# Attention over token rows on 8 cores: late key blocks multiplied only with the query groups that see them

## The chip, the cores and the metric

The kernel runs on all 8 cores of one Trainium2 chip. The metric is the device time in microseconds (us) of the slowest core. The profile shows one execution, on the slowest of its cores (core 7).

## What is computed

The reference takes x of 2 x 1024 x 256 and applies three layers with residuals. The middle one matters here: causal attention with 16 heads of 128 over 1024 tokens of width 256, for each of 2 batches.

```
q, k, v = h @ wq + bq, h @ wk + bk, h @ wv + bv        # per head, q and k with rotary positions
scores = where(causal, q @ k.T / sqrt(128), min)
out = softmax(scores) @ v ;  return out @ wo + bo
```

Ahead of it stands a gated convolution layer, behind it a mixture of 4 experts. A query sees only keys at its own position or before.

## The kernel before

**Shares.** Four cores share a batch (`CORES_PER_BATCH` 4). The 1024 tokens are 8 key blocks of 128 (`KB` 8). Of each block a core owns 32 queries (`OWN` 32), so it has 256 query rows (`ROWS`): row group g, rows 32g to 32g+31, holds its queries of block g. Group g therefore sees key blocks 0 to g. Groups 0 to 3 (rows 0 to 127) are the early queries, with scores over 512 keys ("short"); groups 4 to 7 (rows 128 to 255) are the late ones, with scores over 1024 keys ("long").

**Pairs.** Attention runs over 8 pairs of heads (`PAIRS`). The steps of a pair p are named as in `PAIR_AT` (L135):
- proj (6 per pair, L936): rotary queries and keys; ScalarE, GpSimd and VectorE turn and split them (L837, L803, L882, L889, L845, L893);
- S (4 per pair, L957): scores into `ps_long` or `ps_short`; max (L899), exp (L851), recip (L903) and norm (L807) make probabilities;
- T (6 per pair, L971): four transposes of 128x128 each into `ps_t`; ScalarE rounds them (p_hi, L858) into the high part, VectorE takes the rest (p_lo, L907) into the low part. Blocks 0 to 3 go into `both` (all 256 query rows for each head), blocks 4 to 7 into `late` (only the 128 late rows for each head);
- U (k = 0 and 1, for the two halves of the token width, L987): the probabilities of both heads times the token rows (`tok`), 8 key blocks, into one bank of the ring `ps_ring`, seen as 2 heads x 256 queries; u_hi and u_lo (L862, L911) split the result;
- V (L998) multiplies it with the value weights, W (L1006) with the output weights.

**Precision.** Every operand of these products is held as a high and a low part in the type float32r, and a product is three products: `WHOLE` (L50) is high-high, high-low, low-high. The transposes, the products of `keep_warm` (L1233) and the gate's logits (L1284) are float32 instead. A float32 product that is no transpose stands in the profile as two instructions, a float32r product as one.

**A step U.** It has 8 blocks x 3 products = 24 products. For block b of 0 to 3 the moving operand has 2 heads x (256 - 32b) query rows: 512, 448, 384 and 320 columns, since groups below b don't see the block. For b of 4 to 7 it has 2 x 128 = 256 columns in every block. Each product has its own stationary operand, a 128x128 tile of token rows, and loads it: the profile has as many weight loads (PEld) as products (PE). The step ends with one signal, `u_done`. There are 8 pairs x 2 = 16 steps U.

**Order.** `common_order` (L169) sorts all steps by the numbers written out in the tables `CONV_AT`, `PAIR_AT` and `SPLIT_AT`; each engine issues its share in that order. Nothing in the program computes it from the lengths of instructions. Before U TensorE waits for the ring's bank (`ring_free`) and for all six p_lo of the pair; before T for the p_lo before and for the normalized probabilities.

Of the kernel before, what the change touches and what calls it, by code (L numbers as in the profile page):

```python
# [21 lines left out]
P = 128  # L22
# [14 lines left out]
KB = SEQ // P  # L37
OWN = P // CORES_PER_BATCH
ROWS = KB * OWN
# [13 lines left out]
def heat(nc, sh, step, at):  # L53

    for _ in range(HEAT.get(step, 0)):
        nc.tensor.matmul(at, sh.ident[:], sh.ident[:], start=True, stop=True)
# [15 lines left out]
def wait(eng, sem, value):  # L72

    if value > 0:
        eng.wait_ge(sem, value)
# [618 lines left out]
def piece(i):  # L694

    return ((0, 0), (1, 0), (0, 1), (0, 2), (1, 1), (1, 2))[i]


def attention(nc, sh, ctx, room):

    def sb(name, shape, dt=F32):
        return room.enter_context(nc.sbuf_tensor("b_" + name, shape, dt))
# [15 lines left out]
    both = [[sb(f"both_{part}{i}", [P, KB // 2, 2, ROWS], F32R) for part in "hl"] for i in range(2)]  # L718
    late = [[sb(f"late_{part}{i}", [P, KB // 2, 2, P], F32R) for part in "hl"] for i in range(2)]
# [20 lines left out]
    def ring(op, k, p):  # L740
        return ps_ring[:, RING_OPS.index((op, k, p)) % RING, :]

    def ring_free(eng, op, k, p):

        n = RING_OPS.index((op, k, p)) - RING
        if n < 0:

            last = 2 * IB
            eng.wait_ge(*((sh.silu_done, last - 1), (sh.gate_out, last - 1), (sh.silu_done, last))[n])
        else:  # L750
            before, i, of = RING_OPS[n]
            if before == "proj":
                eng.wait_ge(r_lo, 6 * of + i + 1)
            elif before == "U":
                eng.wait_ge(u_lo, 2 * of + i + 1)
            else:
                eng.wait_ge(o_lo, 2 * of + 2)

    def width(r):
        return ROWS if r == 2 else HALF  # L760
# [160 lines left out]
    def tensor(pe):  # L921
        def step(op, k, p):
            if op == "proj":
                j, r = piece(k)
                ring_free(pe, op, k, p)
                heat(nc, sh, (op, k, p), ring(op, k, p)[:, 0:P])
                pe.wait_ge(weights.qk_lo, 2 * p + j + 1)
                if p + j == 0:

                    pe.wait_ge(*(sh.own_l_done, HALVES) if r == 2 else (sh.h1_l, 2 * (r + 1)))  # L930
                out = ring(op, k, p)[:, 0:width(r)]
                cols = slice(0, ROWS) if r == 2 else slice(r * HALF, (r + 1) * HALF)
                rows = sh.own if r == 2 else sh.h1
                for n, (a, b) in enumerate(WHOLE):
                    for c in range(DC):
                        ins = nc.tensor.matmul(out, weights.qk[p % 2][a][:, j, DC * int(r < 2) + c, :], rows[b][:, c, cols],  # L936
                                               start=(n + c == 0), stop=(n == 2 and c == DC - 1))
                ins.then_inc(proj_done, 1)
            elif op == "S":
                j, short = k // 2, k % 2  # L940

                if p == 0 and k < 2:

                    if k == 0:
                        pe.wait_ge(sh.own_f_done, HALVES)
                        pe.wait_ge(sh.h1_f, 2 * DC * HALVES)
                    else:
                        pe.wait_ge(sh.tok_lo, 2 * HALVES - 1)
                wait(pe, exp_done, 4 * p + k - 1)
                ps = (ps_long, ps_short)[short]  # L950
                heat(nc, sh, (op, k, p), ps[:, 0:P])
                pe.wait_ge(r_lo, 6 * p + (4, 6)[j])
                q = slice(0, P) if short else slice(P, ROWS)
                for half in range(1 if short else HALVES):
                    cols = slice(half * HALF, (half + 1) * HALF)
                    for n, (a, b) in enumerate(WHOLE):
                        ins = nc.tensor.matmul(ps[:, cols], query[j][a][:, q], keys[j][b][:, cols], start=(n == 0), stop=(n == 2))  # L957
                ins.then_inc(s_done, 1)
            elif op == "T":
                j, c = k // 3, k % 3  # L960
                if p + k == 0:
                    pe.wait_ge(sh.gate_out, 2 * IB)
                wait(pe, p_lo, 6 * p + k)
                heat(nc, sh, (op, k, p), ps_t[:, 0:P])
                pe.wait_ge(long_normed, 2 * p + j + 1)
                if c:
                    pe.wait_ge(short_normed, 2 * p + j + 1)
                blocks = range(KB // 2, KB) if c == 0 else range(2 * c - 2, 2 * c)
                parts = [(0, b) for b in blocks] if c == 0 else [(short, b) for b in blocks for short in (1, 0)]
                for at, (short, b) in enumerate(parts):  # L970
                    ins = nc.tensor.transpose(ps_t[:, at * P:(at + 1) * P], prob[j][short][:, b * P:(b + 1) * P],  # L971
                                              sh.ident[:])
                ins.then_inc(t_done, 1)
            elif op == "U":


                ring_free(pe, op, k, p)
                heat(nc, sh, (op, k, p), ring(op, k, p)[:, 0:P])
                if p == 0:
                    pe.wait_ge(sh.tok_lo, 2 * HALVES)  # L980
                pe.wait_ge(p_lo, 6 * p + 6)
                out = ring(op, k, p).rearrange("p (j q) -> p j q", j=2)
                for b in range(KB):
                    first = b * OWN if b < KB // 2 else P
                    for n, (x, y) in enumerate(WHOLE):
                        probs = both[p % 2][y][:, b, :, first:ROWS] if b < KB // 2 else late[p % 2][y][:, b - KB // 2]
                        ins = nc.tensor.matmul(out[:, :, first:ROWS], sh.tok[x][:, b, k * P:(k + 1) * P], probs,  # L987
                                               start=(b + n == 0), stop=(b == KB - 1 and n == 2))
                ins.then_inc(u_done, 1)
            elif op == "V":  # L990
                pe.wait_ge(u_lo, 2 * p + 2)
                pe.wait_ge(weights.vo_lo, 2 * p + k + 1)
                if k == 0:
                    ring_free(pe, op, k, p)
                rows = slice(k * ROWS, (k + 1) * ROWS)
                for n, (a, b) in enumerate(WHOLE):
                    for c in range(DC):
                        ins = nc.tensor.matmul(ring(op, 0, p)[:, rows], weights.vo(p)[a][:, k, c, :], mixed[b][:, c, rows],  # L998
                                               start=(n + c == 0), stop=(n == 2 and c == DC - 1))
                ins.then_inc(v_done, 1)  # L1000
            elif op == "W":
                pe.wait_ge(o_lo, 2 * p + k + 1)
                wo = [part[:, k, DC:DC + 2, :].rearrange("p c n -> p (c n)") for part in weights.vo(p)]
                for r in range(RT):
                    for n, (a, b) in enumerate(WHOLE):
                        ins = nc.tensor.matmul(ps_w[:, r, :], value[a][:, k, r * P:(r + 1) * P], wo[b],  # L1006
                                               start=(p + k + r + n == 0),
                                               stop=(p == PAIRS - 1 and k == 1 and r == RT - 1 and n == 2))
                ins.then_inc(w_done, 1)

        return step
# [410 lines left out]
```

## Time and profile before

| | us |
|---|---|
| median of 3 runs | 309.63 (309.0 to 309.8) |
| the profiled execution | 309.19 |
| its span on core 7, first to last instruction | 307.4 |
| spans of the eight cores | 304.6 to 307.4 |
| TensorE busy (PE) / loading weights (PEld) | 279.5 / 242.3 |
| VectorE / ScalarE / GpSimd busy | 228.7 / 198.0 / 193.6 |

The 1.8 us between the span and the profiled execution's time lie around the program's instructions. Matmuls overlap, so the mean duration of one is longer than the time from its start to the start of the next; the pace of a stream is read from starts. The convolution layer takes the first 75 us or so, the pairs of heads run until 284 us, and the experts fill the rest.

### The profile page before, as it was taken

Reading aid. Unit: us, or ns where it says so; the run is one execution under the profiler, and the core shown is the slowest. Engines: PE = TensorE matmul, PEld = TensorE weight load, DVE = VectorE, ACT = ScalarE, POOL = GpSimd, SP = SyncE. Lnnn points to the kernel's source line nnn. Section 1 sums busy time; section 2 is a strip of 40 time slices with the busy share of each in tenths; the row PEclk is TensorE's granted clock in tenths of the full one; section 3 lists DMA queues with packets and bytes.
Section 4 is the critical chain, followed back from the end, with each engine's and each line's share of the span. In section 5 each row is a group of like instructions: output and inputs, shape, how many; then the busy total and the mean of one; then the engine's idle time right before and its main releaser. Section 6 shows DMA issues by size and latency. Waiting matters only on the chain.

```text
span 307.4 us, 4710 instructions; the slowest of 8 cores (304.6 to 307.4 us)
## 1 busy us (share of the span) xinstructions
PE 279.5 (91%) x1688; PEld 242.3 (79%) x1688; DVE 228.7 (74%) x481; ACT 198.0 (64%) x374; POOL 193.6 (63%) x204
## 2 busy tenths in 40 slices
PE   8987998876767999999999999999999989888996
PEld 7865797864545788889889888888988979777995
DVE  2796497797999688877878887887888885422685
ACT  1466748438797678778787787787877774321160
POOL 1055878724987478479559748849746786875321
PEclk9997999799998999999999999999999999999999
DMA  5990000010040101001200400300120104021001
GB/s 132 301 310 12 0 2 1 0 68 3 0 136 1 68 2 68 0 2 69 70 0 3 136 0 2 136 0 3 49 91 0 69 0 139 0 70 68 2 0 34
DMA packets 7390, 15.77 MB, mean 51 GB/s; under 512 B 1860, under 2 KB 3912, under 8 KB 7240
## 3 DMA queue, kind: packets, MB, share of 16 engines
q1 hardware_dynamic: 7368, 15.48, 15.5%
q8 instruction: 13, 0.21, 0.2%
q14 instruction: 9, 0.07, 0.1%
HBM read 15.22 MB, written 0.26 MB: 50 GB/s over the span
## 4 chain that ended last, share of the span: by engine, by line
PE 65%; DVE 14%; ACT 13%; POOL 4%; issue 3%; DVEq 0%; ACTq 0%; POOLq 0%
PE b_ps_ring L987 18%; PE b_ps_ring L936 14%; PE b_ps_t L971 6%; ACT b_swp L837 6%; PE b_ps_long L957 5%; DVE a_ps_in L540 4%; PE b_ps_ring L998 3%; PE a_ps_out L596 3%; PE b_ps_w L1006 3%; PE a_ps_in L661 3%; PE b_ps_short L957 3%; POOL b_swp L803 2%; PE a_ps_out L675 2%; DVE b_ps_ring L889 1%; PE c_ps_h L1233 1%
## 5 line engine op out<-in xcount | busy, mean ns | idle before, releaser
L837 ACT ACTIVATE b_swp<-b_ps_ring,bias 64x512 f32<-64x512 f32 (+1 forms) x96 | 58.9, 614 | 11.8 <-PE b_ps_ring L936 9.7
L803 POOL TENSOR_TENSOR b_swp<-b_swp,rope 128x512 f32<-128x512 f32 x32 | 41.3, 1290 | 35.4 <-ACT b_swp L837 34.9
L882 DVE SCALAR_TENSOR_TENSOR b_ps_ring<-b_ps_ring,bias,rope 128x512 f32<-128x512 f32 x32 | 24.1, 755 | 11.9 <-ACT b_swp L837 11.8
L889 DVE TENSOR_TENSOR b_ps_ring<-b_ps_ring,b_swp 128x512 f32<-128x512 f32 (+1 forms) x48 | 29.2, 609 | 2.4 <-POOL b_swp L803 1.3
L971 PE MATMUL b_ps_t<-ident,b_prob_long 128*128 128x128 f32 x128 | 25.9, 278 | 2.0 <-DVE b_both_l L907 1.4
L224 POOL TENSOR_TENSOR qk_l<-raw_qk,qk_h 128x512 fp32r<-128x512 f32 x20 | 26.2, 1312 | 0.5
L936 PE MATMUL b_ps_ring<-h_h,qk_h 128*128 128x512 f32 x64 | 22.8, 437 | 3.7 <-DVE b_k_l L893 2.5
L233 POOL TENSOR_TENSOR vo_l<-raw_vo,vo_h 128x512 fp32r<-128x512 f32 x20 | 25.7, 1289 | 0.4
L858 ACT ACTIVATE b_both_h<-b_ps_t 128x512 fp32r<-128x512 f32 (+1 forms) x32 | 17.5, 546 | 12.4 <-PE b_ps_t L971 12.3
L845 ACT ACTIVATE b_k_h<-b_ps_ring 128x512 fp32r<-128x512 f32 x32 | 19.1, 601 | 9.3 <-DVE b_ps_ring L889 9.2
L987 PE MATMUL b_ps_ring<-b_both_h,tok_h 128*128 128x512 f32 (+1 forms) x64 | 23.4, 365 | 1.7 <-DVE b_both_l L907 1.7
L907 DVE TENSOR_TENSOR b_both_l<-b_ps_t,b_both_h 128x512 fp32r<-128x512 f32 (+1 forms) x32 | 19.8, 620 | 6.3 <-ACT b_both_h L858 6.1
L893 DVE TENSOR_TENSOR b_k_l<-b_ps_ring,b_k_h 128x512 fp32r<-128x512 f32 x32 | 21.8, 683 | 3.5 <-ACT b_k_h L845 3.3
L987 PE MATMUL b_ps_ring<-b_both_l,tok_h 128*128 128x512 f32 (+1 forms) x64 | 22.6, 352 | 0.0
L987 PE MATMUL b_ps_ring<-b_both_h,tok_l 128*128 128x512 f32 (+1 forms) x64 | 22.5, 352 | 0.0
L899 DVE CUSTOM_DVE_ANT_0 b_ps_long<-b_ps_long,mask 128x1024 f32<-128x1024 f32 x16 | 19.7, 1229 | 3.8 <-PE b_ps_long L957 3.7
L540 DVE SCALAR_TENSOR_TENSOR a_ps_in<-a_xi,a_par,a_ps_in 128x512 f32<-128x512 f32 x24 | 17.9, 751 | 6.0 <-ACT a_ps_in L444 5.7
L807 POOL TENSOR_SCALAR b_prob_long<-b_prob_long,b_rinv 128x1024 f32<-128x1024 f32 x16 | 18.0, 1126 | 6.5 <-DVE b_rinv L903 6.4
L936 PE MATMUL b_ps_ring<-h_l,qk_h 128*128 128x512 f32 x64 | 20.5, 402 | 0.0
L936 PE MATMUL b_ps_ring<-h_h,qk_l 128*128 128x512 f32 x64 | 20.4, 400 | 0.0
L971 PEld LDWEIGHTS b_ps_t<-ident,b_prob_long 128*128 128x128 f32 x128 | 16.5, 143 | 4.4 <-DVE b_both_l L907 1.8
L971 PE MATMUL b_ps_t<-ident,b_prob_short 128*128 128x128 f32 x64 | 16.0, 277 | 3.7 <-DVE b_late_l L907 2.1
(238 smaller groups left out, 866.2 us busy)
## 6 DMA issues: line engine op xcount, KB each, us to landing
raw_qk<-w_qk_dram SPq DMA_DIRECT2D x10, 512.0 KB, 3.3
raw_vo<-w_vo_dram SPq DMA_DIRECT2D x10, 512.0 KB, 3.3
a_x<-x_dram SPq DMA_DIRECT2D x4, 256.0 KB, 6.3
a_wi<-w_in_t_dram SPq DMA_DIRECT2D x4, 256.0 KB, 7.3
rope<-rope_dram SPq DMA_DIRECT2D x1, 1024.0 KB, 11.9
a_wo<-w_out_t_dram SPq DMA_DIRECT2D x1, 512.0 KB, 8.8
mask<-mask_dram SPq DMA_DIRECT2D x1, 512.0 KB, 11.5
rope_own<-rope_own_dram SPq DMA_DIRECT2D x1, 256.0 KB, 11.5
```

The source lines that it names most:

```text
L224: self.nc.gpsimd.tensor_tensor(self.qk[u % 2][1][:, j], self.raw_qk[:, j], self.qk[u % 2][0][:, j], ALU.subtract).then_inc(self.qk_lo, 1)
L233: self.nc.gpsimd.tensor_tensor(self.vo(u)[1][:, j], self.raw_vo[:, j], self.vo(u)[0][:, j], ALU.subtract).then_inc(self.vo_lo, 1)
L540: nc.vector.scalar_tensor_tensor(out=xc, in0=xi[:, k, lo:lo + HALF], scalar=par[:, k, j:j + 1], in1=xc, op0=ALU.mult, op1=ALU.add).then_in ...
L803: nc.gpsimd.tensor_tensor(swp[:, k % 2, 0:n], swp[:, k % 2, 0:n], table(1, r), ALU.mult).then_inc(sin_done, 1)
L837: ins = nc.scalar.activation(swp[to, k % 2, 0:n], ring("proj", k, p)[of, 0:n], ACT.Identity, bias=sh.bias[of, int(r < 2), head:head + 1])
L882: nc.vector.scalar_tensor_tensor(out=ps, in0=ps, scalar=sh.bias[:, int(r < 2), head:head + 1], in1=table(0, r), op0=ALU.add, op1=ALU.mult) ...
L889: nc.vector.tensor_tensor(ps, ps, swp[:, k % 2, 0:n], ALU.add).then_inc(added, 1)
L893: nc.vector.tensor_tensor(turned(1, j, r), ring("proj", k, p)[:, 0:width(r)], turned(0, j, r), ALU.subtract).then_inc(r_lo, 1)
L936: ins = nc.tensor.matmul(out, weights.qk[p % 2][a][:, j, DC * int(r < 2) + c, :], rows[b][:, c, cols], start=(n + c == 0), stop=(n == 2 an ...
L957: ins = nc.tensor.matmul(ps[:, cols], query[j][a][:, q], keys[j][b][:, cols], start=(n == 0), stop=(n == 2))
L971: ins = nc.tensor.transpose(ps_t[:, at * P:(at + 1) * P], prob[j][short][:, b * P:(b + 1) * P], sh.ident[:])
L987: ins = nc.tensor.matmul(out[:, :, first:ROWS], sh.tok[x][:, b, k * P:(k + 1) * P], probs, start=(b + n == 0), stop=(b == KB - 1 and n == 2))
```

## The change

In the steps U the blocks 4 to 7 get the rule of the blocks before them. The first query row is 32b in every block, also for b of 5, 6 and 7, and the late probabilities are read from column 32b - 128 on.

```diff
                 for b in range(KB):
-                    first = b * OWN if b < KB // 2 else P
+                    first = b * OWN
                     for n, (x, y) in enumerate(WHOLE):
-                        probs = both[p % 2][y][:, b, :, first:ROWS] if b < KB // 2 else late[p % 2][y][:, b - KB // 2]
+                        probs = both[p % 2][y][:, b, :, first:ROWS] if b < KB // 2 else late[p % 2][y][:, b - KB // 2, :, first - P:P]
                         ins = nc.tensor.matmul(out[:, :, first:ROWS], sh.tok[x][:, b, k * P:(k + 1) * P], probs,
                                                start=(b + n == 0), stop=(b == KB - 1 and n == 2))
```

The late products have 256, 192, 128 and 64 columns then, in place of 256 four times. The columns left out hold probabilities that the causal mask (L1400) makes zero. The number of products, their stationary operands, their order, every wait and every signal stay. What fills `late` (T, p_hi, p_lo) stays too.

## Rows read from the trace of the kernel before

**Rows 1.** Spans of the cores, with the mean granted TensorE clock

```profile
core 6: 304.6 us, clock 0.994
core 7: 307.4 us, clock 0.983
```

**Rows 2.** Stretches of core 7: busy time (instructions) of PE, PEld, DVE, ACT, POOL; PEclk, DMA share, GB/s

```profile
56.00:75.00 19.00, 15.46 (x98) 12.90 (x96) 15.47 (x43) 9.80 (x18) 8.41 (x9) 0.91 0.08 28
...
110.00:245.00 135.00, 133.75 (x818) 118.72 (x817) 110.94 (x212) 105.61 (x202) 96.33 (x99) 1.00 0.12 40
```

**Rows 3.** Waits of TensorE from 100 to 284 us: total, times, longest (us)

```profile
PE b_ps_ring L987 <- DVE b_both_l L907: 1.7, 2, 1.2
PE b_ps_w L1006 <- DVE b_value_l L915: 1.5, 1, 1.5
PE b_ps_t L971 <- DVE b_late_l L907: 1.4, 1, 1.4
PE b_ps_t L971 <- DVE b_both_l L907: 1.2, 3, 0.4
```

**Rows 4.** The chain that ended last, in order of time: start us, us, what

```profile
115.80 3.69 PE b_ps_ring L987 x24
...
222.09 0.12 issue
222.21 1.63 PE b_ps_long L957 x6
...
229.62 3.69 PE b_ps_ring L987 x24
233.31 0.43 PE b_ps_t L971 x4
...
270.44 7.66 PE b_ps_ring L987 x48
278.11 1.41 PE b_ps_w L1006 x12
```

**Rows 5.** One step U in the timeline of PE: start us, duration us, instruction

```profile
156.34 0.39 PE L987 MATMUL b_ps_ring<-b_both_h,tok_h 128*128 128x512 f32 x1
...
157.04 0.37 PE L987 MATMUL b_ps_ring<-b_both_h,tok_h 128*128 128x448 f32 x1
...
157.65 0.34 PE L987 MATMUL b_ps_ring<-b_both_h,tok_h 128*128 128x384 f32 x1
...
158.18 0.31 PE L987 MATMUL b_ps_ring<-b_both_h,tok_h 128*128 128x320 f32 x1
...
158.62 0.28 PE L987 MATMUL b_ps_ring<-b_late_h,tok_h 128*128 128x256 f32 x1
...
160.03 0.60 PE L971 MATMUL b_ps_t<-ident,b_prob_long 128*128 128x128 f32 x4
```

**Rows 6.** Weight loads by shape: line, count, busy us, mean ns of one

```profile
L987 PEld LDWEIGHTS b_ps_ring<-b_late_l,tok_h 128*128 128x128 f32 x64 | 12.1, 188 | 0.0
L1284 PEld LDWEIGHTS b_ps_w<-w_gate,c_h2f 128*128 128x128 f32 x8 | 1.0, 192 | 0.0
```

**Rows 7.** Timeline of PEld around the gate's products, which move 4 columns each

```profile
291.01 0.98 PEld L1284 LDWEIGHTS b_ps_w<-w_gate,c_h2f 128*128 128x128 f32 x8
291.91 0.30 PEld L1253 LDWEIGHTS c_ps_h<-c_h_h,qk_h 128*128 128x128 f32 x2
```

**Rows 8.** Timeline of PE: float32 products of 128 and of 256 columns

```profile
284.19 3.73 PE L1233 MATMUL c_ps_h<-ident 128*128 128x128 f32 x32
287.76 0.60 PE L1239 MATMUL c_ps_o<-ident,c_zg 128*128 128x128 f32 x4
...
301.97 1.13 PE L1298 MATMUL c_ps_a<-b,c_comb_t 4*128 4x256 f32 x4
303.02 0.51 PE L1276 MATMUL c_ps_h<-vo_h,c_hm_h 128*128 128x256 f32 x2
```

## The prediction

> **What bounds the kernel now.** I read the spans and clocks first: core 7 ends last, 2.8 us behind the earliest core, at a mean granted clock of 0.983 against 0.994 [rows 1]. The difference between cores is small, so the time has to come out of work that every core does. Then the busy time by stretches: from 110 to 245 us, most of the pairs of heads, TensorE is busy for 133.75 of 135.00 us, VectorE for 110.94, ScalarE for 105.61, GpSimd for 96.33, and the clock is granted in full (1.00, the 2.4 GHz level) [rows 2]. One engine without a gap and three with room: the attention is bound by TensorE. The waits say the same. In 184 us TensorE waits about 5.8 us in 7 waits, and the long ones stand at the ends of the attention [rows 3]. Last the chain: the steps U appear in it as whole pieces of 3.69 us, at 115.80 as at 229.62, and the two of the last pair as one of 7.66 us with products W straight behind [rows 4]. I count 15 of the 16 steps U on the chain; the one that is not (first of the second pair, about 132 us) runs beside a chain through ScalarE and GpSimd.
>
> So a nanosecond less in a step U is nearly a nanosecond less in the kernel, and a nanosecond more is one more. What matters is how the length of a product depends on its columns.
>
> **The pace of a product in U.** I take it from starts, since the durations overlap. Three products each: 512 columns from 156.34 to 157.04, so 233 ns each; 448 columns 203 ns; 384 columns 177 ns; 320 columns 147 ns; and the twelve late ones of 256 columns from 158.62 to 160.03, 117.5 ns each [rows 5]. From 512 down to 256 columns that is a straight line: (233 - 117.5) / 256 = 0.451 ns per column and about 2 ns on top. Down to 256 columns, the columns alone set the pace, and moving operands in two pieces with a gap between them (as in all of these) cost nothing extra.
>
> **The change part by part.**
>
> Count: in a step U the blocks 5, 6 and 7 have 3 products each that go from 256 to 192, 128 and 64 columns. That is 9 products per step, 16 steps, 144 products. Block 4 keeps its 256 columns.
>
> By columns alone a step would lose 3 x (64 + 128 + 192) = 1152 columns. But each product also loads its own 128x128 weights, and that load isn't shortened. The trace has one place where products are far narrower than their loads are long: the gate's products move 4 columns. Their eight loads start at 291.01 and the next load starts at 291.91, so one takes 0.90 / 8 = 112.5 ns [rows 7]. With 4 columns nothing but the load can set that pace. The gate's operands are float32 and those of U float32r, so this is the nearest row and no proof; but a single load is as long in both, 192 and 188 ns from start to end [rows 6], and I take the same spacing for both. The products of 128 columns of `keep_warm` go at (287.76 - 284.19) / 32 = 111.6 ns, the same pace [rows 8].
>
> So a narrowed product takes 112.5 ns in place of 117.5, whatever its width: 192 columns would need 2 + 192 x 0.451 = 89 ns, and 128 and 64 less, all below the load. Gain: 144 x 5.0 ns = 0.72 us, 0.09 us per pair. Of it 15/16 lies on the chain: 0.68 us. Bounds: 0, if the spacing of float32r loads is itself 117.5 ns or the gain is swallowed by waits; and 8.3 us, if no load holds it back (the first rival). I take 0.7 us, because it lies at the row of 4 columns, which is the nearest to a product of 64.
>
> The Trainium skill, "TensorE: Matmul & The Clock Gate", section "LDWEIGHTS (loading the stationary operand)", says that a load takes the number of its columns over 1.2 in ns, so 107 ns for 128, however many columns move behind it. The rule speaks against this change as the row of 112.5 ns does; by its figure the gain would be an estimated 144 x 10.5 ns = 1.5 us in place of 0.7.
>
> Everything else is at nothing, with its reason. No instruction, wait or signal comes or goes, and the order is written out in tables, so no step moves and no DMA is issued elsewhere. The reads of `late` from an offset cost nothing: the blocks 1 to 3 read `both` in the same way and lie on the line. `u_done` could come a little sooner, as the last product has 192 columns less to drain: 0 to 192 x 0.451 = 87 ns, of use only where ScalarE (u_hi) and then V wait for it. At the last step U twelve products W stand between it and V [rows 4], so I take 0. What is late next, if U is shorter: the high and low splits of the turned probabilities, which TensorE waits for already ahead of two steps U and four T [rows 3].
>
> **Sum.** 309.19 us (profiled execution; span 307.4 and 1.8 around it) - 0.7 = 308.5. The median of the runs is 309.63, 0.44 above the profiled one; against it, 308.9. What a measurement of this kernel can tell from no change is about 0.3%, 0.93 us. The forecast is a real but small gain, just inside that.
>
> **The rivals.**
>
> *The load does not bind (7%).* The narrow products follow the line down: 89, 60 and 31 ns. A step gains 3 x (28.5 + 57.5 + 86.5) = 518 ns, 16 steps 8.3 us: 301.3 us. For it: the line has no bend down to 256 columns [rows 5]. Against it: the 112.5 ns at 4 columns, which it can't explain unless float32r loads are spaced closer than float32 ones [rows 6, 7]. The Trainium skill, same page, section "Back-to-back issue gap", gives an isolated product N / 2.4 + 2.5 ns, which is this rival's rule.
>
> *Narrow float32r products fall to the pace of float32 ones (34%).* This is the side on which the change is slower. All float32r products of the kernel move 256 columns or more; there is no row of this type below that, and the only narrow products that aren't transposes are float32, each as two instructions. If the type's single fast pass holds only from some width on, it decides between 256 columns, where the row shows 117.5 ns [rows 5], and 64, where no row is. Price from rows: a float32 instruction of 128 columns takes 112 ns, one of 256 columns (303.02 - 301.97) / 4 = 262 ns [rows 8], so a product of two instructions takes 223 and 525 ns; for 192 columns I take the middle, 374. A step then loses 3 x (256.5 + 105.5 + 105.5) = 1.40 us, 16 steps 22.4 us: 332.0 us. If instead one instruction moves at a quarter of the line's pace, the products take 2 + 4 x 0.451 x columns, so 348, 233 and 117 ns; a step loses 3 x (230.5 + 115.5 + 0) = 1.04 us, 16 steps 16.6 us: 326.2 us. For it: two types of the same size differ by a factor of 4.5 per product of 256 columns in this trace (525 against 117.5 ns), so something makes the float32r pass fast, and all its evidence is at one side of 256. Against it: nothing bends on the line at 320 or 256. TensorE is the bound, so all of the loss would show.
>
> *The gain is swallowed (12%).* 0.09 us per pair is less than the 0.12 us that TensorE idles once per pair ahead of a step S, as at 222.09 [rows 4]. The operands there come through ScalarE, GpSimd and VectorE from the projections; if this path sets the period of a pair, that wait grows by what U gives up: 309.6 us. Against it: the three engines have 24 to 39 us of room in 135 [rows 2].
>
> *The clock (5%).* The steps U would keep the array less occupied per microsecond. Where TensorE had gaps, between 56 and 75 us, the granted clock was 0.91 in the mean [rows 2], so it fell to its lower level (1.2 GHz) for part of that stretch. If that mean held in the 16 steps U, 16 x 3.69 us would grow by 9%, 5.3 us: 315 us. Against it: the loads go on without gaps, and TensorE idles no more than before.
>
> That the change doesn't do what it says, I leave out: the loop has the new widths literally, and only zeros are left out.
>
> **How the numbers follow.** The forecast's own case has 42%, with 308.0 to 309.8 around it: a load spaced as by the 107 ns above, or half of the gain passed on, and half a microsecond of scatter between runs. About a third of it is a gain over 0.93 us. Faster: 0.14 + 0.07 = 0.21. Within 0.3%: 0.28 + 0.12 = 0.40. Slower: 0.34 + 0.05 = 0.39. The range has to reach into the slower rival, since leaving that out would leave out 39%: 308.0 to 329.0. Left out are the first rival (7%) and the upper third of the second (11%). Cases of both signs hold much of the chance, so the likeliest one's range is the narrow one, 308.0 to 309.8; the predicted time is its middle value, 308.9.
>
> **What would show it.** In the profile after, the late products stand in four forms of 48 each. Right: the starts of those of 192, 128 and 64 columns are 112 ns apart, all three alike; a step U takes 3.64 us on the chain; instruction counts stay at 1688. The first rival: starts 89, 60 and 31 ns apart, steps of 3.2 us. The second: starts over 117.5 ns apart at 192 and 128 columns, and, if each product becomes two instructions, 144 more of them; steps of 4.7 to 5.1 us. Swallowed: steps of 3.64 us with longer idle ahead of S or T. The clock: a granted clock under 1.00 between 110 and 245 us. I am wrong in the mechanism if the pace still depends on width below 256 columns.

## The result and the profile after

The changed kernel takes 308.88 us (median of 15 runs, 308.13 to 309.02), the kernel before 309.64 us in the same comparison (15 runs). The ratio is 0.9979, with a 95% interval from 0.9970 to 0.9987: a gain of 0.21%, clear of zero and under the 0.3% named above. In some executions of every kernel a die runs at a lower clock and takes longer; the medians and ratios here and below are of the other executions.

Spans and granted clock of two cores of the changed kernel:

```profile
core 2: 303.8 us, clock 0.994
core 3: 307.0 us, clock 0.978
```

Within one execution the cores differ by 3.2 us, four times the gain. The difference arises ahead of the attention: up to 103 us core 2 has a mean granted clock of 0.98 and core 3 of 0.93, and core 3 reaches its first step U 3.1 us later. From the first step U on the cores agree. So I measured the effect in a **stretch**: from the start of the first step U to the end of the last product W. On core 7 of the kernel before it begins here in the timeline of PE (start, duration):

```profile
106.13 0.47 PE L987 MATMUL b_ps_ring<-b_both_h,tok_h 128*128 128x512 f32 x1
```

and ends with this piece of the chain:

```profile
282.67 1.68 PE b_ps_w L1006 x12
```

That is 284.35 - 106.13 = 178.22 us. On core 7 after the change the timeline and the chain have

```profile
105.10 0.47 PE L987 MATMUL b_ps_ring<-b_both_h,tok_h 128*128 128x512 f32 x1
```

```profile
280.77 1.68 PE b_ps_w L1006 x12
```

and 282.45 - 105.10 = 177.35 us.

Over all eight cores it is 178.11 to 178.22 us before and 177.31 to 177.39 us after. **The stretch lost 0.80 us** (mean of the eight cores), known to about 0.1 us, where whole runs scatter by nearly a microsecond. TensorE is as busy as before and at the full clock (core 3, columns as in [rows 2]):

```profile
110.00:245.00 135.00, 133.82 (x821) 118.49 (x821) 111.10 (x214) 105.29 (x202) 96.14 (x99) 1.00 0.12 40
```

The late products of one step U after the change, in the timeline of PE (core 3):

```profile
159.36 0.25 PE L987 MATMUL b_ps_ring<-b_late_h,tok_h 128*128 128x192 f32 x1
159.45 0.28 PE L987 MATMUL b_ps_ring<-b_late_l,tok_h 128*128 128x192 f32 x1
159.56 0.28 PE L987 MATMUL b_ps_ring<-b_late_h,tok_l 128*128 128x192 f32 x1
159.67 0.25 PE L987 MATMUL b_ps_ring<-b_late_h,tok_h 128*128 128x128 f32 x1
159.76 0.28 PE L987 MATMUL b_ps_ring<-b_late_l,tok_h 128*128 128x128 f32 x1
159.87 0.28 PE L987 MATMUL b_ps_ring<-b_late_h,tok_l 128*128 128x128 f32 x1
159.98 0.25 PE L987 MATMUL b_ps_ring<-b_late_h,tok_h 128*128 128x64 f32 x1
160.06 0.28 PE L987 MATMUL b_ps_ring<-b_late_l,tok_h 128*128 128x64 f32 x1
160.17 0.28 PE L987 MATMUL b_ps_ring<-b_late_h,tok_l 128*128 128x64 f32 x1
160.28 0.66 PE L971 MATMUL b_ps_t<-ident,b_prob_long 128*128 128x128 f32 x4
```

and their weight loads, in the timeline of PEld:

```profile
159.47 0.19 PEld L987 LDWEIGHTS b_ps_ring<-b_late_h,tok_l 128*128 128x128 f32 x1
159.59 0.19 PEld L987 LDWEIGHTS b_ps_ring<-b_late_h,tok_h 128*128 128x128 f32 x1
159.70 0.19 PEld L987 LDWEIGHTS b_ps_ring<-b_late_l,tok_h 128*128 128x128 f32 x1
159.81 0.19 PEld L987 LDWEIGHTS b_ps_ring<-b_late_h,tok_l 128*128 128x128 f32 x1
159.92 0.19 PEld L987 LDWEIGHTS b_ps_ring<-b_late_h,tok_h 128*128 128x128 f32 x1
160.03 0.19 PEld L987 LDWEIGHTS b_ps_ring<-b_late_l,tok_h 128*128 128x128 f32 x1
160.14 0.19 PEld L987 LDWEIGHTS b_ps_ring<-b_late_h,tok_l 128*128 128x128 f32 x1
...
160.28 0.42 PEld L971 LDWEIGHTS b_ps_t<-ident,b_prob_long 128*128 128x128 f32 x4
```

The loads go like a clock: 160.14 - 159.47 = 0.67 us for six, 112 ns each, whether 192, 128 or 64 columns follow. The starts of the products are uneven (80 to 90 ns from the first to the second product of a width, 110 elsewhere). They read well if a start is recorded when the columns of the product before are through, though its own load is still running: the narrower the product before, the earlier the start of the next, and the later its columns. So pace is to be read from the loads here, and not from starts.

The chain shows what a whole step gives (core 7, after; the pieces of the kernel before are 3.69, 0.44, then 3.71 and 0.70 us):

```profile
183.21 0.49 PE b_ps_t L971 x4
183.70 2.80 PE b_ps_ring L936 x12
186.50 0.70 PE b_ps_short L957 x3
187.20 0.44 PE b_ps_t L971 x4
187.63 3.57 PE b_ps_ring L987 x24
191.20 0.78 PE b_ps_ring L936 x6
```

The step U in it is 0.14 us shorter (3.57 in place of 3.71), but what stands behind it is longer: the four transposes 0.49 in place of 0.44 us, the projection 0.78 in place of 0.70 us. Part of the 0.14 us is only the early record of the last start. Net, the first step of such a pair gains 0.08 us and the second 0.03 to 0.05 us. In the third to fifth pair, the middle pairs, a period (from the start of one pair's first step U to that of the next) is 24.37 us before and 24.25 us after.

The other pairs differ. From the start of one step U to the start of the next, in the mean of the eight cores, 12 of the 16 steps got shorter. **Four stayed the same within 0.004 us: the second to the fourth and the eleventh** (14.50, 9.66, 16.59 and 8.06 us). The gain of TensorE is swallowed there. The last pair, from its first step U to the end of the stretch, gained 0.20 us (13.89 to 13.69), more than any other.

### The profile page after: what moved, and what is told of

Same layout as the page of the kernel before. It is cut to its first block, busy times and chain, and to the rows that moved or that the text cites. A ratio compares the mean times of both kernels' runs of the same rounds, so it can differ in the third digit from the quotient of the medians.

```text
span 307.0 us, 4710 instructions; the slowest of 8 cores (303.8 to 307.0 us)
## 1 busy us (share of the span) xinstructions
PE 280.7 (91%) x1688; PEld 242.5 (79%) x1688; DVE 227.2 (74%) x481; ACT 197.3 (64%) x374; POOL 193.7 (63%) x204
## 4 chain that ended last, share of the span: by engine, by line
PE 66%; DVE 15%; ACT 11%; issue 3%; POOL 3%; DVEq 0%; ACTq 0%; POOLq 0%
PE b_ps_ring L987 18%; PE b_ps_ring L936 15%; PE b_ps_t L971 6%; PE b_ps_long L957 5%; ACT b_swp L837 5%; DVE a_ps_in L540 4%; PE a_ps_out L596 3%; PE b_ps_ring L998 3%; PE b_ps_w L1006 3%; PE b_ps_short L957 3%; PE a_ps_in L661 3%; PE a_ps_out L675 2%; POOL b_swp L803 2%; DVE b_ps_ring L889 2%; DVE b_ps_ring L882 1%
## 5 line engine op out<-in xcount | busy, mean ns | idle before, releaser
L936 PE MATMUL b_ps_ring<-h_h,qk_h 128*128 128x512 f32 x64 | 22.9, 439 | 3.2 <-DVE b_k_l L893 2.1
L893 DVE TENSOR_TENSOR b_k_l<-b_ps_ring,b_k_h 128x512 fp32r<-128x512 f32 x32 | 21.7, 681 | 3.4 <-ACT b_k_h L845 3.3
L936 PE MATMUL b_ps_ring<-h_h,qk_l 128*128 128x512 f32 x64 | 20.9, 408 | 0.0
L936 PE MATMUL b_ps_ring<-h_l,qk_h 128*128 128x512 f32 x64 | 20.9, 408 | 0.0
```

The source lines that it names most:

```text
L893: nc.vector.tensor_tensor(turned(1, j, r), ring("proj", k, p)[:, 0:width(r)], turned(0, j, r), ALU.subtract).then_inc(r_lo, 1)
```

## The experiments

All compare with the kernel before; the stretch is over the eight cores. The first row is the change itself. Where the order changes or a product is left out (e2, e3, e7, e9), the flag `stop` moves to the product that is then the last; that line isn't shown. The ratio of e9 rests on two executions.

| run | ratio to before (95%) | stretch, us |
|---|---|---|
| the change | 0.9979 (0.9970 to 0.9987) | 177.31 to 177.39 |
| e1_all64 | 0.9961 (0.9946 to 0.9976) | 177.04 to 177.17 |
| e6_mid64 | 0.9973 (0.9962 to 0.9984) | 177.32 to 177.37 |
| e3_late_back | 0.9984 (0.9973 to 0.9994) | 177.56 to 177.61 |
| e8_weave | 0.9966 (0.9953 to 0.9978) | 177.06 to 177.16 |
| e5_f32_b7 | 1.0125 (1.0105 to 1.0146) | 181.82 to 181.88 |
| e4_t_rows | 1.0254 (1.0233 to 1.0276) | 185.51 to 187.11 |
| e7_drop1 | 0.9942 (0.9926 to 0.9958) | 176.18 to 176.27 |
| e2_no_b7 | 0.9908 (0.9892 to 0.9924) | 174.95 to 175.11, one core 176.28 |
| e9_no_b7_pool | 0.9877 (0.9848 to 0.9906) | 174.25 to 174.34 |
| e10_pool | 0.9958 (0.9933 to 0.9983) | 177.36 to 177.43 |

### Does the width matter below the load? (e1, e6)

```diff
# e1_all64
+                    first = 7 * OWN if b >= KB // 2 else first
# e6_mid64
+                    first = 7 * OWN if b > KB // 2 else first
```

> All twelve late products of a step U move only the 64 columns of group 7; the columns of groups 4 to 6 in the blocks 4 to 6 are left out of the sum. The changed kernel is taken at 308.9 us. Theory (the weight load sets the pace below about 245 columns): the nine narrowed products don't change, the three of block 4 go from 117.5 to 112 ns, 16 steps x 3 x 5.5 ns = 0.26 us, so 308.6 us, and all loads in the late part are 112 ns apart. Rival (the pace still follows the columns, the load only adds to it): the change left out 1152 columns per step for 0.7 us; this leaves out 1152 more, so 308.2 us. Rival (the load does not bind): 16 x 3 x (87 + 58 + 29) ns = 8.3 us less, 300.6 us.

> The changed kernel with blocks 5 and 6 cut to the 64 columns of block 7 (their groups 5 and 6 are left out of the sum): 576 columns less per step, half of what the change left out. Theory (below the load's length the width is nothing): no change; the stretch from the first step U to the last product W stays at 177.3 us (it was 178.1 before the change, within 0.05 us on every core), 308.9 us in all. Rival (part of the gain is by columns): half of the change's 0.8 us once more, 176.9 us in that stretch, 308.5 us in all.

In e6 576 columns less per step moved the stretch by nothing: 177.32 to 177.37 against 177.31 to 177.39 us. In e1, where block 4 joins, it fell by 0.23 us in the mean; 0.26 was expected from the load, 0.7 from columns (the change's gain repeated). Both runs speak for the load, and against both rivals. The whole times agree but couldn't have told: e1's median is 308.00 us, e6's 308.87 us, and the intervals of their ratios overlap.

### Does the order matter? (e3)

```diff
-                for b in range(KB):
+                for b in (0, 1, 2, 3, 7, 6, 5, 4):
```

> The changed kernel with the late blocks in the order 7, 6, 5, 4, so that a product of 256 columns ends the step in place of one of 64; nothing is left out. Theory: the narrow last product is worth more than 5 ns only where a short weight load follows (the transposes T behind the first step U of a pair): there the changed kernel went from the first start of block 5 to the second transpose's load in 977 ns, against 9 x 117.5 = 1057 ns before, 80 ns less and not 45. With the order turned this falls back to 9 x 5.5 = 50 ns in every step: 8 x 0.03 us = 0.25 us more than the changed kernel, 309.1 us, and the starts in the trace show it. Rival (order is nothing, the step gains the same wherever the narrow products stand): 308.9 us with the same 80 ns.

The stretch rose by 0.23 us to 177.56 to 177.61 us, near the 0.25 expected, and the chain of core 7 has the steps of the kernel before again behind U, with U itself shortened by 0.04 us:

```profile
181.39 3.65 PE b_ps_ring L987 x24
185.04 0.44 PE b_ps_t L971 x4
```

The 0.23 us is not 8 times 0.03, though: the agreement of the sum is luck. The 0.03 us stand in the first steps U of the third, fourth, fifth and seventh pair, 0.12 us together. The first, second and sixth pair don't change by more than 0.013 us, and the second step U of the seventh, which has transposes behind it too, by 0.003, for a reason that is open. The last pair alone is 0.10 us longer, and no transposes stand behind its steps U. There V waits for u_lo. After the change, on core 7:

```profile
276.25 0.60 ACT L862 ACTIVATE b_mixed_h<-b_ps_ring 128x512 fp32r<-128x512 f32 x1 [3.04 <-PE b_ps_ring L987]
276.88 0.69 DVE L911 TENSOR_TENSOR b_mixed_l<-b_ps_ring,b_mixed_h 128x512 fp32r<-128x512 f32 x1 [2.16 <-ACT b_mixed_h L862]
277.63 0.50 PE L998 MATMUL b_ps_ring<-b_mixed_h,vo_h 128*128 128x256 f32 x2
```

V starts 0.06 us after u_lo ends, as in the kernel before (279.46 and 279.52 us) and in e3. From the first step U of the last pair to V it takes 9.08 us before, 8.87 after and 8.96 in e3 (core 7). So a narrow product at the very end is worth another 0.09 us there, near the 87 ns that the 192 columns less would take: `u_done` comes sooner.

So a narrow product saves 5.5 ns where a 128-column load of the same kind follows and some 30 ns more ahead of a transpose, whose load is shorter: 0.14 us from start to end against 0.19. That the next load sets its time is my reading. The loads' even spacing, this run and e8 agree with it; none takes the load by itself.

### Is a narrow float32r product already a float32 one? (e5)

```diff
+                        rows = sh.tok[x][:, b, k * P:(k + 1) * P]
+                        if b == KB - 1:
+                            rows, probs = rows.bitcast(F32), probs.bitcast(F32)
```

> The changed kernel with the operands of block 7's products (64 columns) read as float32 in place of float32r. Theory (a narrow float32r product is one load and one pass at full pace; a float32 one is two loads): each of the 48 products goes from 112 to 2 x 112 ns, 5.4 us more, 314.3 us, with 48 more matmul instructions in the profile. Rival (narrow float32r products had fallen to the pace of float32 ones already): no change, 308.9 us.

The profile has 1736 matmuls in place of 1688, and the stretch is 4.5 us longer. In the middle pairs the period rose from 24.25 to 24.91 us: 0.66 us for 6 products, 110 ns each, one load. It falls short of 5.4 us in the first two pairs and around the sixth, where TensorE waits anyway. So a narrow float32r product is not two instructions. The rival's other form, one instruction at a quarter of the pace, is ruled out elsewhere: at 192 and 128 columns it would take 348 and 233 ns, where the loads are 112 ns apart. At 64 columns it would take 117 ns, which e6 (no change) and e8 (0.20 us for such a product and a transpose) speak against.

### Can the transposes shrink too, now that nobody reads the columns? (e4)

```diff
-                    ins = nc.tensor.transpose(ps_t[:, at * P:(at + 1) * P], prob[j][short][:, b * P:(b + 1) * P],
-                                              sh.ident[:])
+                    first = b * OWN - P if c == 0 else b * OWN * short
+                    first = first if p and first in (2 * OWN, 3 * OWN) else 0
+                    ins = nc.tensor.transpose(ps_t[:, at * P + first:(at + 1) * P], prob[j][short][first:P, b * P:(b + 1) * P],
+                                              sh.ident[first:P, first:P])
```

> The changed kernel; from the second pair on the transposes T of late blocks 6 and 7 and of the short blocks 2 and 3 take only the rows of the groups that see the block (64 and 32 rows of probabilities, so 64 and 32 moving columns). The columns not written are read by nobody since the change. Theory (a transpose is paced by its 128 moving columns, 109 ns, its load taking half as long): each of 8 transposes per pair falls to about 60 ns, 7 pairs x 8 x 50 ns = 2.8 us less, 306.1 us. Rival (a smaller tile of the array makes TensorE drain between it and a full one): three or four drains of about 160 ns (a duration of 270 ns less the 110 between starts) per such T, 4 of them per pair: some 1.8 us more per pair, 321 us. Rival (the transposes' pace is their load): no change, 308.9 us.

It is slower by 2.5%, the second outcome in kind, though milder: 1.28 us per middle pair, not 1.8. One such T in the timeline of PE (core 7):

```profile
178.32 0.28 PE L973 MATMUL b_ps_t<-ident,b_prob_short 64*128 64x64 f32 x1
178.53 0.33 PE L973 MATMUL b_ps_t<-ident,b_prob_long 128*128 128x128 f32 x1
178.79 0.24 PE L973 MATMUL b_ps_t<-ident,b_prob_short 32*128 32x32 f32 x1
178.96 0.33 PE L973 MATMUL b_ps_t<-ident,b_prob_long 128*128 128x128 f32 x1
```

The starts lie 210, 260 and 170 ns apart, where full transposes are 109 ns apart (four take 0.44 us). Each change between 128 rows and 64 or 32 takes 60 to 150 ns more than that. The Trainium skill, "TensorEngine Tiling (Array Packing)", section "Key Properties", says that changing the tiling mode drains TensorE. The longer spacing agrees with it; no run separates the change of rows from the change of columns. Four cores take about 185.6 us in the stretch and four about 187.0, for a reason that I haven't found.

### Does what TensorE saves reach the end? (e2, e7, e9, e10)

```diff
# e2_no_b7: block 7 left out
-                for b in range(KB):
+                for b in range(KB - 1):
# e7_drop1: its last product left out
+                        if (b, n) == (KB - 1, 2):
+                            continue
# e9_no_b7_pool is e2 with this, e10_pool the change with this
+                part = prob[k][short][:, 0:OWN] if short else prob[k][short][:]
```

> The changed kernel without the three products of block 7 in each step U (its share is left out of the sum). Theory (TensorE is the bound and gives back what it saves): 16 x 3 x 112 ns = 5.4 us less, 303.5 us, though these products move only 64 columns each. Rival (gains of TensorE are swallowed by the path through ScalarE, GpSimd and VectorE): the 0.12 us waits ahead of S grow, and less than half of it shows, over 306.2 us. Rival (a product costs what its columns cost): 16 x 3 x 31 ns = 1.5 us, 307.4 us.

Only 2.3 us of the 5.4 came through, 306.69 us. My theory missed here. The four steps U that gained nothing from the change gain nothing here either (14.50, 9.66, 16.59 and 8.07 us), though TensorE has 0.34 us less to do in each. They account for 1.3 us of the missing 3.1. Elsewhere new waits came up. From 156 to 245 us on core 7 the wait of TensorE's loads for the low part of the keys grew from `PEld b_ps_ring L936 <- DVE b_k_l L893: 0.3, 1, 0.3` to:

```profile
PEld b_ps_ring L936 <- DVE b_k_l L893: 1.5, 4, 0.7
```

and in the pair from 203 to 227 us the chain left TensorE for GpSimd:

```profile
204.31 1.13 POOL b_prob_long L807
205.44 0.70 POOL base L412
206.14 0.58 POOL qk_h L220
206.72 1.26 POOL vo_l L233
207.98 1.25 POOL qk_l L224
209.22 0.68 POOL b_prob_short L807
209.90 1.27 POOL b_swp L803
```

> The changed kernel without the last product of block 7 in each step (its third, low token part by high probabilities, left out of the sum): one load of 112 ns less per step, 1.8 us in all, 0.22 us per pair. Theory (there is a limit: TensorE's savings pass whole until the path through ScalarE, GpSimd and VectorE sets the period, and the run without block 7, which gave 2.3 of 5.4 us, is beyond it): 1.6 us or more show, the stretch from first U to last W is 175.7 us or less. Rival (savings pass at one share, 2.3 / 5.4, everywhere): 0.8 us, 176.5 us in that stretch.

It came out between the two, 1.1 us. The four steps U pass nothing here either, which makes 0.45 us of the 0.7 that are missing. The periods tell more than the sum: two of the middle pairs take 24.03 us, the whole 0.22 us less, and the pair from 203.8 to 228.0 us takes 24.18, 0.07 less. That is the pair with the extra step `base` on GpSimd, and in e2 it takes 24.19, no less. So savings pass whole up to a limit, and the limit differs from pair to pair. In the four steps U named above it is reached already in the kernel before.

> The kernel without block 7's products, and with GpSimd's work cut: the short probabilities are normalized in their first 32 of 512 columns only, with all signals kept (some 0.6 us less on GpSimd twice per pair; the rest of the short probabilities stays unnormalized). The run without block 7 alone took 175.05 us from first U to last W, 2.3 us under the changed kernel in place of 5.4. Theory (that run is limited by the path through GpSimd, which stands in its chain from 204.3 to 211.2 us, ahead of a projection): with GpSimd relieved more of the 5.4 us show, at least 1 us more, under 174.0 us in that stretch. Rival (the limit is VectorE or ScalarE, busier than GpSimd): GpSimd's relief is worth less than 0.3 us, 174.8 us or more.

> The changed kernel with the same cut of GpSimd's work alone, as a control. Theory (with block 7's products in place TensorE is the bound from pair to pair, and only the first and last pairs wait for others): the pairs between 156 and 228 us keep their period of 24.25 us within 0.05, and the whole stretch from first U to last W loses less than 0.8 us at its two ends. Rival (the changed kernel is limited by GpSimd's path already): the period falls by 0.1 us or more.

With GpSimd relieved, e9 gained 0.8 us over e2 (expected: 1 or more; rival: under 0.3), 0.35 us of it in the pair from 203 to 227 us alone (24.19 to 23.84). GpSimd's path was a part of the limit and not all of it. Of the other 2.3 us, 1.3 fall on the four steps U, which don't move in e9 either; which engine holds them, and the rest, is open. With block 7's products in place (e10) the same relief moves nothing: the stretch stays at 177.4 us and the middle pairs at 24.25 us, as expected. Together with e7 this says that in the middle pairs of the changed kernel TensorE is the bound.

### A version that uses the rule (e8)

Where a T follows a U, block 7's products are kept back and issued between its transposes:

```diff
+                    if held:
+                        args, last = held.pop(0)
+                        ins = nc.tensor.matmul(*args, start=False, stop=last)
+                        if last:
+                            ins.then_inc(u_done, 1)
                     ins = nc.tensor.transpose(ps_t[:, at * P:(at + 1) * P], prob[j][short][:, b * P:(b + 1) * P],
... (in step U)
+                        if b == KB - 1 and then[op, k, p] == "T":
+                            held.append((args, n == 2))
```

> The changed kernel; where a step T follows a step U, the three products of block 7 are issued between its transposes, one ahead of each of the first three; nothing is left out. Theory (the time from one product to the next is the longer of its own columns and the next one's load; a product of 64 columns has 31 ns of columns, a transpose's load takes about 53 ns and its columns 109 ns): each narrow product ahead of a transpose costs 55 to 85 ns in place of 112, 0.05 to 0.15 us per pair, 0.4 to 1.2 us in all: 308.1 us, and under 177.0 us from first U to last W. Rival (a float32 transpose and a float32r product don't overlap, or u_done coming later stalls ScalarE): no gain, 308.9 us or more.

The loads of the weave (PEld, core 7):

```profile
182.76 0.24 PEld L978 LDWEIGHTS b_ps_ring<-b_late_l,tok_h 128*128 128x128 f32 x1
...
182.96 0.25 PEld L978 LDWEIGHTS b_ps_ring<-b_late_h,tok_l 128*128 128x128 f32 x1
```

A narrow product and a transpose together take 0.20 us in place of 0.22. Of the three products only two gain, since in the changed kernel the last one stood ahead of a transpose already: about 0.05 us for each step U with a T behind. The stretch lost 0.25 us, to 177.1 us, under the low end of what I expected. The 0.05 us came in each of the middle pairs and 0.12 in the seventh, which has two such steps. The first, second and sixth pair pass nothing, and the last has no T behind a step U. The median is 308.73 us. It is the best version found that leaves nothing out, by a margin that whole runs don't separate from the change.

## Why the prediction came out as it did

- **The bound.** TensorE sets the period in the middle pairs: confirmed by e10 and by e7. Not everywhere: I put 15 of the 16 steps U on the chain, and 12 gave time back. The chain before shows three of the other four, and yet they pass nothing, even where 0.34 us is left out (e2). That a piece stands on the chain isn't enough; another path of nearly the same length may run beside it. The two waits of 0.2 us ahead of a projection and a step S, which I left out of the sum of 5.8 us, lie in that part.
- **The term of the sum.** The loads after are 112 ns apart for all three widths, and e6 shows that the width is nothing below the load. That is the mechanism I had, with 5.5 ns per product in place of 5.0. The sum was mis-sized a little: 0.68 us forecast, 0.80 measured in the stretch, 0.76 between the medians. It lies so close partly by luck: 12 steps in place of 15 take away about 0.15 us, and the next two points add 0.2.
- **What was missed.** I put the narrow last product at nothing. Behind most first steps U of a pair come transposes, and ahead of them it gave 0.03 us more in each of four pairs. I had also put the earlier `u_done` at 0, because twelve products W stand between the last step U and V. They don't cover the path through u_hi and u_lo: V waits for it before and after, and the last pair gained 0.09 us more by it. e3 took away both.
- **A sign that failed.** I said that the starts of the narrow products would be 112 ns apart, all alike, and a step 3.64 us. The starts are uneven and the step 3.57 us; by the reading above, records of starts run ahead of the columns. Only the loads are even.
- **The rivals.** The load does bind (e1, e6). Narrow float32r products don't fall to float32's pace (the loads after, e5, e6); this rival had 34% and had set the upper end of the range at 329 us, since no row of its kind lay below 256 columns. The gain was swallowed whole in four of 16 steps U, so this rival was right in a part; from about 0.1 us per step on a saving is swallowed in more of them (e2, e7). The clock stayed at 1.00 from 110 to 245 us.
- **The page.** The load of 107 ns that the Trainium skill gives ("TensorE: Matmul & The Clock Gate", "LDWEIGHTS (loading the stationary operand)") is in kind what the trace shows, with 112 ns measured from load to load. By 107 ns the gain would have been 1.5 us, about double the measured one.

## What to carry to other kernels

Before narrowing a product on TensorE, look at the load of its stationary operand: here 128 float32r columns take 112 ns, as long as some 245 moving columns, and below that only fewer or shorter loads help. A product seems to cost the longer of its own columns and the load behind it, so a narrow one belongs ahead of a short load, or at the end of a step that another engine waits for. For effects under 0.3%, look for a stretch of the trace that all cores repeat, and check the periods within it: they show how much saving the next engine lets through, and where a sum is right only because its errors cancel.

## What was unexpected

- Cores reach the first step U between 103.5 and 106.6 us in one execution, the later the lower their mean granted clock up to 103 us (0.98 at the earliest, 0.93 at the latest), and then agree within 0.1 us over 177 us.
- Between transposes of 128 rows and of 64 or 32, each change takes 60 to 150 ns more than the 109 ns from one full transpose to the next.
- The start of a narrow product's successor is recorded some 80 ns ahead of what the spacing of the loads allows (the last load begins at 160.14 us, 112 ns later is 160.25; the start of its product stands at 160.17).
